# Expert tiles with the first layer's weights stationary, copied on chip, b1 as the Gelu's bias, 39 slot tiles

### What does this kernel compute?

```python
xn = (x - mu) * jax.lax.rsqrt(var + LN_EPS) * gamma + beta
probs = jax.nn.softmax(jnp.einsum('bld,de->ble', xn, gate_w), axis=-1)
w, idx = jax.lax.top_k(probs, TOP_K)          # TOP_K = 2 of E = 8
w = w / jnp.sum(w, axis=-1, keepdims=True)
cw = jnp.sum(w[..., None] * jax.nn.one_hot(idx, E, dtype=x.dtype), axis=2)
h = jax.nn.gelu(jnp.einsum('bld,edh->eblh', xn, w1) + b1[:, None, None, :], approximate=False)   # h: 1024 wide
out_e = jnp.einsum('eblh,ehd->ebld', h, w2) + b2[:, None, None, :]
output = jnp.einsum('ble,ebld->bld', cw, out_e) + residual
```

### What was edited?

First layer: the tile's w1 (128 x 2048) is copied by VectorE into a double buffer `w1s`, and 128 x 128 blocks of it are stationary while the 128 rows are moving, so that the hidden layer comes out turned; the eight transposes and their two copies go. ScalarE reads each 128 x 128 block from PSUM, with b1 (turned once at the start) as the Gelu's bias by a register's column. TensorE's step becomes: first layer of s+1, turn the rows of s+2, second layer of s. The second layer has two PSUM banks. SyncE no longer loads b1 in each tile. There are 39 slot tiles.

```diff
-SLOT_TILES = 2 * (TILES + E // 2)
+SLOT_TILES = 2 * TILES + E - 1
...
         @block.sync
             def load(s, j, store):
...
                 sp.wait_ge(x_turned, s - 1 + LEAD)
                 sp.dma_start(rows[:, j, :], slots[ds(s * P, P), :]).then_inc(rows_loaded[j], 16)
-                sp.wait_ge(h_biased, s - 1 + LEAD)
-                sp.dma_start(b1r[:, j, :], a["L0_ffn_b1"][ds(e, 1), :].partition_broadcast(P)).then_inc(b1_loaded[j], 16)
                 sp.wait_ge(y_biased, s - 1 + LEAD)
                 sp.dma_start(b2r[:, j, :], a["L0_ffn_b2"][ds(e, 1), :].partition_broadcast(P)).then_inc(b2_loaded[j], 16)
                 if store:
                     sp.dma_start(results[ds((s - 2) * P, P), :], y[:, j, :]).then_inc(stored[j], 16)
+            sp.dma_start(b1r[:], a["L0_ffn_b1"].rearrange("e (f p) -> (e f) p", p=P)).then_inc(b1_loaded, 16)
...
         @block.tensor
             def first_layer(s, j):
-                e = pe.value_load(tile_expert[0:1, ds(s, 1)], min_val=0, max_val=E - 1)
+                pe.wait_ge(w_put, s + 1 + LEAD)
                 pe.wait_ge(x_evac, s * DC + DC + LEAD)
-                pe.wait_ge(h_biased, s - 1 + LEAD)
-                for nb in range(2):
+                pe.wait_ge(h_act, (s - 1) * FC + LEAD)
+                for f in range(FC):
                     for c in range(DC):
-                        mm = nc.tensor.matmul(ps[:, HB + 2 * j + nb, :], xt[:, j, c, :],
-                                              w1[:, ds(e * (DC * FF) + (c * FF + nb * 512), 512)],
+                        mm = nc.tensor.matmul(ps[:, HB + 2 * j + f // 4, (f % 4) * P:(f % 4) * P + P],
+                                              w1s[:, j, c * FF + f * P:c * FF + f * P + P], xt[:, j, c, :],
                                               start=(c == 0), stop=(c == DC - 1))
...
             def second_layer(s, j):
                 e = pe.value_load(tile_expert[0:1, ds(s, 1)], min_val=0, max_val=E - 1)
-                pe.wait_ge(g_evac_act, s + 1 + LEAD)
-                pe.wait_ge(g_evac_dve, s + 1 + LEAD)
-                pe.wait_ge(y_biased, s + LEAD)
+                pe.wait_ge(h_act, s * FC + FC + LEAD)
+                pe.wait_ge(y_biased, s - 1 + LEAD)
...
             def step(s, j, nxt):
                 if nxt:
-                    turn_rows(*nxt)
-                turn_hidden(s, j)
-                if nxt:
                     first_layer(nxt[0], nxt[2])
+                    turn_rows(nxt[0] + 1, *nxt[3:])
                 second_layer(s, j)
...
         @block.scalar
             def gelu(s, j):
-                act.wait_ge(h_biased, s + 1 + LEAD)
-                nc.scalar.activation(hid[:, j, :], hid[:, j, :], ACT.Gelu).then_inc(h_act, 1)
...
+                e = act.value_load(tile_expert[0:1, ds(s, 1)], min_val=0, max_val=E - 1)
                 act.wait_ge(y_done, s - 1 + LEAD)
+                for f in range(FC):
+                    if f % 4 == 0:
+                        act.wait_ge(h_done, s * 2 + f // 4 + 1 + LEAD)
+                    nc.scalar.activation(hid_t[:, j, f, :], ps[:, HB + 2 * j + f // 4, (f % 4) * P:(f % 4) * P + P], ACT.Gelu,
+                                         bias=b1t[:, ds(e * FC + f, 1)]).then_inc(h_act, 1)
+            def step(s, j):
+                gelu(s, j)
+                rows_out(s + 2, j)
...
         @block.vector
+            def put_weights(s, j):
+                e = dve.value_load(tile_expert[0:1, ds(s, 1)], min_val=0, max_val=E - 1)
+                dve.wait_ge(h_done, s * 2 - 2 + LEAD)
+                nc.vector.tensor_copy(w1s[:, j, :], w1[:, ds(e * (DC * FF), DC * FF)]).then_inc(w_put, 1)
...
-                nc.vector.tensor_tensor(y[:, j, :], ps[:, YB, 0:D], b2r[:, j, :], ALU.add).then_inc(y_biased, 1)
+                nc.vector.tensor_tensor(y[:, j, :], ps[:, YB + j, 0:D], b2r[:, j, :], ALU.add).then_inc(y_biased, 1)
...
+            with dve.Fori(0, LAST // 2 - 1) as u:
+                put_weights(u * 2 + 2, 0)
+                add_b2(u * 2, u, 0)
+                put_weights(u * 2 + 3, 1)
+                add_b2(u * 2 + 1, u, 1)
```

More of the change, by code:

```diff
@@ L810, in expert_tiles @@
         rows = sb("rows", [P, 2, D])
-        b1r = sb("b1r", [P, 2, FF])
+        b1r = sb("b1r", [E * FC, P])
+        b1t = sb("b1t", [P, E * FC])
         b2r = sb("b2r", [P, 2, D])
         xt = sb("xt", [P, 2, DC, P])
-        hid = sb("hid", [P, 2, FF])
         hid_t = sb("hid_t", [P, 2, FC, P])
         y = sb("y", [P, 2, D])
[L817 to L821, removed]
+        w1s = sb("w1s", [P, 2, DC * FF])
+        rows_loaded, b2_loaded, stored = ([sem(f"{n}{j}") for j in range(2)] for n in ("rows_loaded", "b2_loaded", "stored"))
+        b1_loaded, b1_turned, b1_ready = sem("b1_loaded"), sem("b1_turned"), sem("b1_ready")
+        x_turned, x_evac, w_put, h_done, h_act, y_done, y_biased = (sem(n) for n in (
+            "x_turned", "x_evac", "w_put", "h_done", "h_act", "y_done", "y_biased"))
+        XB, HB, YB = 0, 2, 6
         NT = SLOT_TILES
+        LAST = NT - 1
         block = ctx.enter_context(nc.Block())
@@ L826, in _ @@
         def _(sp):
-            for s in rows_loaded + b1_loaded + b2_loaded + stored:
+            for s in rows_loaded + b2_loaded + stored:
                 sp.sem_inc(s, LEAD)
@@ L841, in load @@
                     sp.dma_start(results[ds((s - 2) * P, P), :], y[:, j, :]).then_inc(stored[j], 16)
+            sp.dma_start(b1r[:], a["L0_ffn_b1"].rearrange("e (f p) -> (e f) p", p=P)).then_inc(b1_loaded, 16)
             for j in range(2):
                 load(j, j, False)
-            with sp.Fori(1, NT // 2) as u:
+            with sp.Fori(1, LAST // 2) as u:
                 for j in range(2):
                     load(u * 2 + j, j, True)
+            load(LAST, 0, True)
+            for s in (LAST - 1, LAST):
+                sp.wait_ge(y_biased, s + 1 + LEAD)
+                sp.dma_start(results[s * P:(s + 1) * P, :], y[:, s % 2, :]).then_inc(stored[s % 2], 16)
             for j in range(2):
[L849 to L852, removed]
+                sp.wait_ge(stored[j], (NT + 1 - j) // 2 * 16 + LEAD)
         @block.tensor
         def _(pe):
-            for s in (x_turned, h_done, g_turned, y_done):
+            for s in (x_turned, h_done, y_done):
                 pe.sem_inc(s, LEAD)
@@ L866, in first_layer @@
             def first_layer(s, j):
-                e = pe.value_load(tile_expert[0:1, ds(s, 1)], min_val=0, max_val=E - 1)
+                pe.wait_ge(w_put, s + 1 + LEAD)
                 pe.wait_ge(x_evac, s * DC + DC + LEAD)
-                pe.wait_ge(h_biased, s - 1 + LEAD)
-                for nb in range(2):
+                pe.wait_ge(h_act, (s - 1) * FC + LEAD)
+                for f in range(FC):
                     for c in range(DC):
-                        mm = nc.tensor.matmul(ps[:, HB + 2 * j + nb, :], xt[:, j, c, :],
-                                              w1[:, ds(e * (DC * FF) + (c * FF + nb * 512), 512)],
+                        mm = nc.tensor.matmul(ps[:, HB + 2 * j + f // 4, (f % 4) * P:(f % 4) * P + P],
+                                              w1s[:, j, c * FF + f * P:c * FF + f * P + P], xt[:, j, c, :],
                                               start=(c == 0), stop=(c == DC - 1))
[L875 to L883, removed]
                     if f % 4 == 3:
-                        mm.then_inc(g_turned, 1)
+                        mm.then_inc(h_done, 1)
             def second_layer(s, j):
                 e = pe.value_load(tile_expert[0:1, ds(s, 1)], min_val=0, max_val=E - 1)
-                pe.wait_ge(g_evac_act, s + 1 + LEAD)
-                pe.wait_ge(g_evac_dve, s + 1 + LEAD)
-                pe.wait_ge(y_biased, s + LEAD)
+                pe.wait_ge(h_act, s * FC + FC + LEAD)
+                pe.wait_ge(y_biased, s - 1 + LEAD)
                 for f in range(FC):
-                    mm = nc.tensor.matmul(ps[:, YB, 0:D], hid_t[:, j, f, :], w2[:, ds(e * (FC * D) + f * D, D)],
+                    mm = nc.tensor.matmul(ps[:, YB + j, 0:D], hid_t[:, j, f, :], w2[:, ds(e * (FC * D) + f * D, D)],
                                           start=(f == 0), stop=(f == FC - 1))
@@ L898, in step @@
                 if nxt:
-                    turn_rows(*nxt)
-                turn_hidden(s, j)
-                if nxt:
                     first_layer(nxt[0], nxt[2])
+                    turn_rows(nxt[0] + 1, *nxt[3:])
                 second_layer(s, j)
+            pe.wait_ge(b1_loaded, 16)
+            nc.tensor.transpose(ps[:, XB + 1, 0:E * FC], b1r[:, :], ident[0:E * FC, 0:E * FC]).then_inc(b1_turned, 1)
             turn_rows(0, 0, 0)
@@ L907, in _ @@
             first_layer(0, 0)
[L908 to L912, removed]
+            turn_rows(1, 0, 1)
+            with pe.Fori(0, LAST // 2 - 1) as u:
+                step(u * 2, 0, (u * 2 + 1, u, 1, u + 1, 0))
+                step(u * 2 + 1, 1, (u * 2 + 2, u + 1, 0, u + 1, 1))
```

(49 more changed lines are left out.)

### Where does the old version spend its time?

One profiled execution on the slowest core, in us unless ns is written; L12 is line 12 of the kernel. 1 busy time (PEld: TensorE's weight loads), 2 busy tenths in 40 slices (PEclk: granted clock), 3 DMA queues, 4 the chain that ended last, 5 costly groups with the idle time before them and its releaser, 6 DMA issues. The chain is left out here.

```text
span 1862.7 us, 27328 instructions
## 1 busy us (share of the span) xinstructions
PE 1630.1 (88%) x9257; PEld 1067.7 (57%) x9258; DVE 959.9 (52%) x1778; ACT 759.0 (41%) x1430; POOL 475.5 (26%) x517
## 2 busy tenths in 40 slices
PE   1799999999999999999999972229999999478998
PEld 0466666666666666666666652216666666345566
DVE  4355556555555555555565656202222222577875
ACT  1355455545554454545544531012222222234554
POOL 1132332333333323332333321330000000653220
PEclk9999999999999999999999995569999999699999
DMA  4100000000000000000000019133333332300000
GB/s 161 31 1 13 1 12 12 12 1 12 12 1 12 12 13 1 12 13 7 7 13 4 1 36 325 38 101 102 115 102 115 104 113 88 118 21 20 23 12 23
DMA packets 66432, 84.81 MB, mean 46 GB/s; under 512 B 7532, under 2 KB 56600, under 8 KB 66328
## 3 DMA queue, kind: packets, MB, share of 16 engines
q1 hardware_dynamic: 63256, 75.02, 12.4%
q0 software_dynamic: 3072, 8.39, 1.4%
HBM read 66.62 MB, written 16.78 MB: 45 GB/s over the span
## 5 line engine op out<-in xcount | busy, mean ns | idle before, releaser
L590 DVE TENSOR_SCALAR_CACHE_REDUCE at_probs<-ps,at_ctx_nmx 128x1024 f32<-128x1024 f32 x256 | 318.6, 1282 | 301.6 <-PE ps L380 301.6
L357 POOL TENSOR_SCALAR at_probs<-at_probs,at_rden 128x1088 f32<-128x1088 f32 x256 | 296.7, 1172 | 164.2 <-DVE at_rden L598 164.2
L532 ACT ACTIVATE at_pt<-ps 128x512 f32<-128x512 f32 x256 | 138.9, 595 | 487.1 <-PE ps L394 487.1
L525 ACT ACTIVATE at_probs<-at_probs,at_nmx 128x1088 f32<-128x1088 f32 x256 | 306.4, 1202 | 7.2 <-DVE at_probs L590 6.8
L394 PEld LDWEIGHTS ps<-ident,at_probs 128*128 128x128 f32 x2048 | 227.2, 141 | 119.1 <-issue 66.1
L394 PE MATMUL ps<-ident,at_probs 128*128 128x128 f32 x2048 | 272.8, 276 | 2.4 <-ACT at_pt L532 2.4
L380 PE MATMUL ps<-at_k_nat,at_q_nat 64*128 64x512 f32 x1024 | 254.4, 615 | 5.8 <-issue 2.6
L415 PE MATMUL ps<-at_pt,at_v_tok 128*64 128x256 f32 x2048 | 249.1, 385 | 0.0
L415 PEld LDWEIGHTS ps<-at_pt,at_v_tok 128*64 128x64 f32 x2048 | 135.8, 136 | 95.0 <-issue 37.7
L604 DVE COPY at_pt<-ps 128x512 f32<-128x512 f32 x256 | 164.4, 684 | 48.4 <-PE ps L394 48.4
L352 POOL COPY at_probs<-at_s_ctx 128x128 f32<-128x128 f32 x128 | 37.0, 289 | 541.1 <-PE ps L400 396.0
(11 more groups left out here) (225 smaller groups left out, 1938.8 us busy)
## 6 DMA issues: line engine op xcount, KB each, us to landing
ex_b1r<-in_L_ffn_b SPq DMA_DIRECT2D x40, 512.0 KB, 3.8
ex_w<-in_L_ffn_w SPq DMA_DIRECT2D x16, 1024.0 KB, 12.8
slot_rows<-zero SPq DMA_DIRECT2D x1, 5120.0 KB, 16.5
ex_rows<-slot_rows SPq DMA_DIRECT2D x40, 128.0 KB, 2.1
ex_b2r<-in_L_ffn_b SPq DMA_DIRECT2D x40, 128.0 KB, 2.9
slot_results<-ex_y SPq DMA_DIRECT2D x40, 128.0 KB, 2.7
at_w_pair<-in_L_xattn_Wkv SPq DMA_DIRECT2D x32, 128.0 KB, 2.4
x_sb<-in_x SPq DMA_DIRECT2D x1, 2048.0 KB, 9.0
```

The lines of the kernel that those rows point to most:

```text
L357: nc.gpsimd.tensor_scalar(cols, cols, rden[:, g % SLOTS, h:h + 1], 1.0, ALU.mult, ALU.mult).then_inc(normed, 1)
L525: nc.scalar.activation(cols, cols, ACT.Exp, bias=nmx[:, s, h:h + 1], scale=-1.0, accum_out=den[:, s, h:h + 1]).then_inc(exp_done, 1)
L532: nc.scalar.activation(pt[:, (m // 2) % 2, 0, 4 * i:4 * i + 4, (m % 2) * P:(m % 2) * P + P], ps[:, TB + i, :].rearrange("p (c q) -> p c q" ...
L590: nc.vector.tensor_scalar(probs[:, s, token_cols(h)], psf[:, 1024 * h:1024 * h + TOK], -1.0, ctx_nmx[:, t // 4, c:c + 1], ALU.mult, ALU.mi ...
```

### How fast was the old version?

| | |
|---|---|
| time, median of 3 runs | 1864.43 us (1863.17 to 1864.98) |
| the profiled execution's own time | 1864.47 us |
| its span in the profile | 1862.7 us |
| mean granted TensorE clock | 0.95 |
| busy: TensorE, VectorE, ScalarE, GpSimd | 1630.1, 959.9, 759.0, 475.5 us |
| stretch 1460 to 1560 us (inside `expert_tiles`): TensorE, VectorE, ScalarE busy | 97.73, 27.54, 27.59 us of 100 |
| granted clock in that stretch | 1.00 |

### Faster or slower?

Run time went up by 2.8%.

| | before | after |
|---|---|---|
| time, median (lowest to highest) | 1864.70 us (1863.17 to 1866.82) | 1915.84 us (1912.75 to 1919.96) |
| ratio after to before, 95% interval | | 1.0275 (1.0252 to 1.0298) |
| profiled execution: own time, span | 1864.47 us, 1862.7 us | 1917.16 us, 1915.3 us |
| first to last b2 addition of the expert tiles | 1259.2 to 1584.9 us, 40 tiles | 1259.4 to 1638.2 us, 39 tiles |

The change made the kernel slower by about 51 us. The last line of the table has all of it: the stage from its first to its last b2 addition takes 378.8 us instead of 325.7, 53.1 us more, and the span grew by 52.6 us.

What follows compares the result with a forecast made beforehand. The prediction took a loop through the rows' issue and landing to bound the expert tiles: 9.0 us each, 39 tiles 351 us against 337. With under 1 us at the start, 14 us slower, less a little: 1877 us, range 1856 to 1893.

Steps and rivals of the forecast that it cites:

- held by this loop and not by TensorE: Expert tiles: second layer, b2 addition, SyncE's issue, rows' landing and turn take 8.9 us, above TensorE's 7.8; slower by over 0.2%: 0.70.
- TensorE alone would need 7.8 us a tile: TensorE's work per expert tile: first layer 3.9 us, second layer about 3.5, turn of rows about 0.4; transposes gone.
- 0.121 had been forecast: Time in us of one of the new first layer's 32 instructions, from a float32 product of that shape; 3.9 us together.
- turn and start of the second layer would take 0.45 us: Last part of the loop on TensorE, after the rows land: about 0.45 us of the loop's 8.9 us.
- the register read behind the wait a guessed 0.2 us: TensorE's register read ahead of the second layer may show behind the wait for rows, adding 0.2 us, a guess.
- rows would land 0.1 us sooner without the b1 traffic: Rows' DMA in the loop: landing takes 2.1 us and may come 0.1 us sooner without b1 loads.
- the forecast's 9.0 us a tile: Whole loop per expert tile: 8.9 us, with 0.2 us for the register read and rows perhaps 0.1 us sooner.
- instead of 4.17: Loop part from the second layer's start to the end of the b2 addition, 4.17 us from the earlier trace.
- against 337 us: Expert tiles of the kernel before: 40 tiles at 8.43 us each on TensorE take 337 us.
- 12 us were forecast: Whole kernel: 14 us slower from 351 against 337 us and under 1 us at the start, less a little: 1877 us.

### Why the prediction had the mechanism and missed the size

**The main cause of the measured outcome** is a loop from tile to tile that the change closed. SyncE issues the rows of tile s+1 only behind the b2 addition of tile s-2, the b2 load of tile s and the store of the result of s-2, and the change moved the turn of these rows on TensorE from behind the second layer of tile s-1 to in front of it. The loop second layer, b2 addition, SyncE's queue, rows' DMA, turn, second layer takes 9.86 us at full clock, where TensorE's own work on a tile takes 7.24. With the rows alone issued ahead of that wait the kernel took 1805.24 us, 111 us less than the changed kernel and 57 us less than the kernel before, and TensorE was busy 100 us of 100 in the middle of the stage.

- **That the tile would be held by this loop and not by TensorE, so that the kernel would be slower: right.** TensorE waited 1.4 to 1.5 us for the rows' DMA in each tile. Moving only the store behind the rows took 0.56 us off that wait and 27 us off the time.
- **That TensorE alone would need 7.8 us a tile: right, a little high.** The new first layer took 0.118 us for an instruction where 0.121 had been forecast, and with the rows ahead the whole tile took 7.24 us. That is 1.2 us less than the 8.43 us of the kernel before, and the loop hid it.
- **That turn and start of the second layer would take 0.45 us, and the register read behind the wait a guessed 0.2 us: this is the step that failed.** From the turn's first instruction to the second layer's it is 1.07 us in the trace after, in place of these 0.65. The expert's number is read into a register by TensorE's sequencer between turn and second layer. In the kernel before, this read ran while 3.5 us of matmuls queued ahead of it were still being worked off, and did not show; behind the wait for rows only two transposes stand ahead of it. With the read alone moved to the head of the step the 1.07 us became 0.31 us and the kernel took 1874.80 us, 41 us less. The Trainium skill gives a `tensor_load` a floor of about 600 ns (page "DMA: Bandwidth & Descriptors", section "Latency and other measured facts"). The trace differs, and the measurement decides: the TENSOR_LOAD itself took 0.30 us in the median of 39 and 0.297 at the least, and the 0.75 us a tile that its move gained are more than the load alone, since the register operations around it moved with it.
- **That the granted clock stays at full speed: assumed without a word, and wrong.** In the kernel before the granted clock was 1.00 from 1260 to 1560 us. In the changed kernel TensorE stands idle twice in each tile, and nine of 36 tiles had a second layer of about 5.3 instead of 3.7 us, at 1.2 GHz: 14 us in all, 0.39 us a tile in the mean.
- **That rows would land 0.1 us sooner without the b1 traffic: wrong.** The median stayed at 2.1 us, and with TensorE's resumption it was 2.28 us in the mean from the issue of the rows to the turn, where 2.0 had been forecast.

In sum, the forecast's 9.0 us a tile became 9.86 us where the clock was full and 10.23 us in the mean. Of the 0.86 us, about 0.4 are turn and register read, 0.3 the rows' landing with TensorE's resumption behind it, 0.1 the way from the second layer through the b2 addition (4.29 us in the mean instead of 4.17). 39 x 10.23 = 399 us against 337 us would be 62 us more. The stage's end gives some 10 us of it back, since its last two tiles have no rows to wait for: their b2 additions follow within 10.5 us, not 20. That leaves the 51 to 53 us measured, where 12 us were forecast.

What stays open: why the clock fell in some tiles. It fell in nine of 36 tiles with 0.64 us of gap in front of the second layer and 1.5 us in front of the turn, in six of 36 with 0.64 and 0.9 us, and in none with 1.5 us in front of the turn alone. The busy share does not tell the last two apart: TensorE was busy 251.09 us of 300 (83.7%) where the clock fell six times and 242.47 us of 290 (83.6%) where it did not. No run separates the number of gaps from their place. What the 39th instead of the 40th tile brings by itself was not run either; by the distances it is one tile of 7 to 10 us in any version.

### What carries over to other kernels?

When a change moves a consumer ahead within a pipelined step, follow its input back to what issues it: a prefetch that was early enough behind one stage can be half a tile late behind another, and the cost is the whole loop, queue, DMA and all. A load that needs nothing but a free buffer should stand ahead of waits for other tiles' results in an in-order queue; here that one move turned 2.75% slower into 3.1% faster. And a register read that did not show behind queued work showed as 0.75 us a tile behind a wait, so put it ahead of the wait.

### What did the runs show of the hardware that was not expected?

- TensorE's clock fell to 1.2 GHz in nine of 36 tiles of a stage in which no single gap was longer than 1.8 us; with the gap between turn and second layer taken away, and the longer one left, it stayed at 2.4 GHz throughout.
- A register read on TensorE's sequencer, a TENSOR_LOAD of 0.30 us that the profile page does not list, added 0.75 us to each tile's path behind a wait, and nothing where TensorE still had queued matmuls to work off.
- ScalarE loaded a table of 1.28 us in every other tile of the changed kernel though only Gelu and Identity run there, where the kernel before loaded one at the start of the stage; with the rows issued ahead it was still there and TensorE had no idle time, so it lay off the path; the Gelus are due only after the next first layer. Why it is loaded again was not found out.
